# Cross-attention and experts on one core: the projections' normed units turned by DMA as half floats, and one block for projections and attention

## The chip, the cores and the metric

The kernel runs on one core of a Trainium2 chip. The metric is the device time of one execution in microseconds (us); the kernel before was run three times, and the median counts. TensorE does the matmuls and writes PSUM; ScalarE, VectorE and GpSimd do the elementwise work (GpSimd on SBUF only); SyncE and ScalarE issue the DMAs.

## The reference, cut to what matters

```python
x = x + cross_attention(layernorm(x), ctx)      # x (2, 512, 1024), ctx (2, 1024, 1024)
x = x + experts(layernorm(x))

def cross_attention(lat, ctx):
    kv = concatenate([ctx, lat], axis=1)        # 1536 tokens per batch
    q = rms_norm((lat @ Wq) per head, q_norm_w) # 32 heads of 128
    k = rms_norm((kv @ Wk) per head, k_norm_w)  # 8 heads, each for 4 query heads
    v = kv @ Wv
    return softmax(q k^T / sqrt(128)) v @ Wo
# experts: router, top 16 of 64, softmax gates, two low-rank products
```

All values are float32. The kernel keeps that accuracy by splitting each operand into a high part, rounded to the matmul's format (fp32r), and a low rest, and doing three matmuls for each product (`split_matmul`, L51 to L53: high x high, high x low, low x high).

## The kernel before, in words

Three stages follow each other: `projections`, `attention`, `experts`. The change touches the first, the start of the second, and how the two are joined.

**Projections.** For each of two batches there are 80 units of work: 24 key units (2 column chunks of 512, which are 4 heads, by 12 token tiles of 128), 24 value units, and 32 query units (8 chunks by 4 token tiles). A unit is 24 matmuls of 128x512 into one of four PSUM banks `ps_u`. Key and query units are normed per head: ScalarE squares (L366), VectorE sums (L474), scales and adds epsilon (L477), ScalarE takes the root (L370), VectorE takes the reciprocal (L482) and multiplies (L485) into `kn`. Then TensorE turns the four 128x128 blocks (L281) into `ps_t`, one unit later; ScalarE copies out the high part (L375 for keys, L380 for queries with the norm weights as a scale), VectorE the rest (L492, L497), and ScalarE issues two DMAs of 256 KB that store them in HBM (L385, L387). Value units go out from `ps_u` directly (L410, L513).

The context pieces and weight pieces (1 MB each, two staging buffers) are loaded by SyncE (L169). The first three are split by ScalarE and VectorE (L354, L465), all others by GpSimd alone: a conversion (L217) and one subtraction (L219) of 128x2048. The x rows are normed over tokens on VectorE (L529 to L543), turned on TensorE (L308) into `ps_x` and split (L418, L520) into `kvx_hi` and `kvx_lo`. `SPREAD_AT` and `NORM_AT` say after which unit each of the token tiles is handled. Both batches run through one hardware loop (`Fori`), keys, values, queries, with an inner loop over pairs of query chunks.

**Attention.** It is a block of its own: its engines wait for all stores of the projections (`stores_done`). The first keys, queries and values are loaded by `Loads.first`, issued by SyncE at the end of the projections' program. Per tile of 128 query rows it makes three score products, takes the maximum (VectorE), the exponential (ScalarE), and writes the probabilities as two half-float rows in `rows` (two buffers), high and rest, which SyncE turns by DMA (L908) into `pt`; GpSimd converts them back (L980, L982) for the second product. `acc`, the residual, is loaded at its start by one DMA (L951) on SyncE's queue, which waits for all stores first.

**Experts** come last; they matter here only as rows in which GpSimd and VectorE work at the same time (L1302, L1468).

Each engine runs its instructions in program order, and waits on semaphores; DMAs of one queue are issued in its engine's order.

Of the kernel before, what the change touches and what calls it, by code (L numbers as in the profile page):

```python
# [26 lines left out]
NB = 2  # L27
# [28 lines left out]
def projections(nc, x, ctx_t, w_kvq, q_norm, k_norm, ident, xt, arena_a, arena_b, loads, s_st, k_s, v_s, q_s):  # L56
# [9 lines left out]
    UNITS = 2 * NKV * KT + NQC * QT  # L66
    NORMS = NKV * KT + NQC * QT
    OUTS = UNITS
    ITEMS = CP + WP * (2 * NKV + NQC)
    K_UNITS = NKV * KT  # L70
    V_UNITS = NKV * KT


    NORM_AT = {0: 0, 1: 1, 3: 2, 4: 3}
    SPREAD_AT = {2: 0, 3: 1, 5: 2, 6: 3}

    with ExitStack() as ctx:
# [3 lines left out]
        def sem(name):  # L81
            return ctx.enter_context(nc.semaphore(name))

        kvc_hi = arena_a[:, :].rearrange("p (j t) -> p j t", j=DC)
# [6 lines left out]

        sq = sb("sq", [P, CW])
        kn = sb("kn", [P, 2, CW])
        e_hi = sb("e_hi", [P, 2, CW], F32R)
# [7 lines left out]
        ps_u = ctx.enter_context(nc.psum_tensor("ps_u", [P, 4, CW], F32))  # L102
        ps_t = ctx.enter_context(nc.psum_tensor("ps_t", [P, 2, CW], F32))
# [5 lines left out]
        s_fhi = sem("a_fhi")  # L109
# [4 lines left out]
        s_carry = sem("a_carry")  # L114
        s_id = sem("a_id")
        s_unit = sem("a_unit")
        s_sq = sem("a_sq")
        s_ssum = sem("a_ssum")
        s_rs = sem("a_rs")
        s_dv = sem("a_dv")  # L120
        s_var = sem("a_var")
        s_sqrt = sem("a_sqrt")
        s_kn = sem("a_kn")
        s_tr = sem("a_tr")
        s_ehi = sem("a_ehi")
        s_elo = sem("a_elo")

        s_lnv = sem("a_lnv")
        s_lnq = sem("a_lnq")
        s_xn = sem("a_xn")  # L130
# [3 lines left out]
        block = ctx.enter_context(nc.Block())  # L134
# [3 lines left out]
        head_items = [("w", 0, 0), ("c", 0, 0), ("w", 0, 1), ("c", 0, 1), ("c", 0, 2), ("c", 0, 3)]  # L138
        head_items += [("w", ci, p) for ci in range(1, 2 * NKV) for p in range(WP)]
        W_READY = {0: 3, 1: CP + 2 * WP, 2: CP + 3 * WP, 3: CP + 4 * WP}  # L140
        C_READY = [2, 4, 5, 6]
        SHARED = 3

        def out_of_norm(m):

            return m if m < K_UNITS else m + V_UNITS

        def tokens(t):

            if t < SC // P:  # L150
                return kvc_hi, kvc_lo, slice(t * P, (t + 1) * P)
# [554 lines left out]
def attention(nc, stores, loads, wo, x, wr_t, acc, ident, p16, stage, hgw, norm, s_wr):  # L706
# [31 lines left out]
    with ExitStack() as ctx:  # L738
# [394 lines left out]
        def _(dve):  # L1133
# [59 lines left out]
            for k in range(1, KVH + 1):  # L1193
                run(k)
# [336 lines left out]
```

## Time and profile before

| | us |
|---|---|
| three runs | 2684.05, 2676.99, 2684.10; median 2684.05 |
| profiled execution, time and span | 2681.27 and 2679.5 |
| projections, first product to end of last product's unit | 12.96 to 977.77 |
| attention, first scores | 986.12 |
| experts, first instruction on the chain of waits | 2469.21 |
| landing of a key load, a query load, a query store (high, low) of 256 KB | 3.5, 3.2, 2.5 and 2.8 |

Busy times are shares of the span. In the tables of the profile PE is TensorE, PEld its weight loads, DVE VectorE, ACT ScalarE, POOL GpSimd, SP SyncE; a q behind a name is that engine's DMA queue. TensorE's matmuls overlap: the distance between starts is the pace, not the duration. The granted clock is given as a share of full speed.

### The profile page before, as it was taken

How to read it: one execution, taken by the hardware profiler on the slowest of the kernel's cores; microseconds unless marked ns; L12 is line 12 of the kernel's file. 1: busy time of each engine (PE TensorE's matmuls, PEld its weight loads, DVE VectorE, ACT ScalarE, POOL GpSimd, SP SyncE). 2: the span in 40 equal slices, each digit the busy share in tenths (PEclk: the TensorE clock that was granted, in tenths of full speed). 3: DMA queues.
4: the chain of work that ended last, by engine and by line, in shares of the span. 5: the costliest groups of instructions: out<-in, count | busy, mean ns of one | idle time of the engine just before them, and what ended most of it. 6: DMA issues, size and time to landing. Idle time of an engine off the chain costs nothing. (4 is left out here: it accounts for less than half of the span.)

```text
span 2679.5 us, 36400 instructions
## 1 busy us (share of the span) xinstructions
PE 2583.9 (96%) x11392; PEld 2093.4 (78%) x11392; DVE 1623.5 (61%) x2785; ACT 1215.9 (45%) x1908; POOL 1511.3 (56%) x1860
## 2 busy tenths in 40 slices
PE   6999999899999988999999999999999999998999
PEld 5888888688888866788887788887887888886777
DVE  6431244453114447877787777777877787773642
ACT  3211122222112237766666666666666666662210
POOL 4210455531035506877878778778787787783421
PEclk9999999999999999999999999999999999999999
DMA  6443455553445659999999999999999999992411
GB/s 201 137 134 95 149 181 181 159 176 115 124 130 177 223 168 206 225 207 209 223 195 222 208 210 213 213 206 219 194 225 209 207 217 209 210 197 49 140 48 40
DMA packets 1084536, 472.35 MB, mean 176 GB/s; under 512 B 817089, under 2 KB 1005505, under 8 KB 1084353
## 3 DMA queue, kind: packets, MB, share of 16 engines
q1 hardware_dynamic: 912800, 382.04, 64.2%
q10 hardware_dynamic: 171552, 88.10, 11.1%
q8 instruction: 86, 1.41, 0.2%
q14 instruction: 98, 0.79, 0.1%
HBM read 180.62 MB, written 88.08 MB: 100 GB/s over the span
## 5 line engine op out<-in xcount | busy, mean ns | idle before, releaser
L1150 DVE TENSOR_REDUCE mx<-ps_s 128x1 f32<-128x512 f32 x768 | 527.7, 689 | 261.5 <-PE ps_s L53 258.7
L980 POOL TENSOR_SCALAR arena_a<-pt 128x512 fp32r<-128x512 f16 x756 | 467.7, 619 | 373.7 <-PE ps_o L53 293.1
L1095 ACT ACTIVATE ps_s<-ps_s,nm 128x1536 f32<-128x1536 f32 x256 | 387.9, 1515 | 332.1 <-DVE nm L1179 332.1
L1142 DVE SCALAR_TENSOR_TENSOR rows<-ps_s,ri,rows 128x512 f16<-128x512 f32 (+1 forms) x512 | 517.3, 1010 | 18.3 <-ACT rows L1105 17.3
L982 POOL TENSOR_SCALAR arena_b<-pt 128x512 fp32r<-128x512 f16 x768 | 475.5, 619 | 8.1 <-PE ps_o L53 7.1
L1105 ACT ACTIVATE rows<-ps_s,ri 128x512 f16<-128x512 f32 (+1 forms) x512 | 432.7, 897 | 96.7 <-DVE ri L1160 95.8
L217 POOL TENSOR_SCALAR w_hi<-stage_a 128x2048 fp32r<-128x2048 f32 x46 | 88.7, 1929 | 568.9 <-PE ps_u L53 528.4
L51 PE MATMUL ps_s<-arena_a,arena_b 128*128 128x512 f32 x768 | 307.2, 400 | 31.4 <-DVE rows L1142 25.4
L51 PE MATMUL ps_o<-arena_a 128*128 128x512 f32 x768 | 304.5, 396 | 9.9 <-POOL arena_b L982 6.8
L51 PE MATMUL ps_u<-w_hi,kvx_hi 128*128 128x512 f32 x768 | 306.7, 399 | 2.8 <-DVE e_lo L513 2.8
L53 PE MATMUL ps_s<-arena_a,arena_b 128*128 128x512 f32 x768 | 304.4, 396 | 0.0
L52 PE MATMUL ps_o<-arena_b,arena_a 128*128 128x512 f32 x768 | 302.3, 394 | 0.0
L52 PE MATMUL ps_s<-arena_a,arena_b 128*128 128x512 f32 x768 | 302.1, 393 | 0.0
L53 PE MATMUL ps_o<-arena_a 128*128 128x512 f32 x768 | 300.3, 391 | 0.0
L53 PE MATMUL ps_u<-w_hi,kvx_lo 128*128 128x512 f32 x768 | 300.2, 391 | 0.0
L52 PE MATMUL ps_u<-w_lo,kvx_hi 128*128 128x512 f32 x768 | 299.4, 390 | 0.0
L474 DVE TENSOR_REDUCE ss<-sq 128x4 f32<-128x512 f32 x112 | 76.7, 685 | 346.2 <-ACT sq L366 346.2
L366 ACT ACTIVATE sq<-ps_u 128x512 f32<-128x512 f32 x112 | 67.0, 598 | 385.6 <-PE ps_u L53 385.5
L1048 PE MATMUL ps_m<-wo_hi,arena_b 128*128 128x512 f32 x624 | 225.4, 393 | 1.9 <-DVE acc L1174 1.7
L51 PE MATMUL ps_u<-w_hi,arena_a 128*128 128x512 f32 x512 | 205.3, 401 | 19.5 <-DVE arena_b L465 13.0
L219 POOL TENSOR_TENSOR w_lo<-stage_a,w_hi 128x2048 fp32r<-128x2048 f32 x46 | 212.2, 4612 | 3.8
L51 PEld LDWEIGHTS ps_s<-arena_a,arena_b 128*128 128x128 f32 x768 | 145.4, 189 | 81.7 <-DVE rows L1142 44.0
(147 smaller groups left out, 4426.8 us busy)
## 6 DMA issues: line engine op xcount, KB each, us to landing
stage_a<-in_w_kvq SPq DMA_DIRECT2D x48, 1024.0 KB, 5.9
q_hi_s<-e_hi ACTq DMA_DIRECT2D x64, 256.0 KB, 2.5
q_lo_s<-e_lo ACTq DMA_DIRECT2D x64, 256.0 KB, 2.8
arena_b<-q_hi_s SPq DMA_DIRECT2D x64, 256.0 KB, 3.2
arena_b<-q_lo_s SPq DMA_DIRECT2D x64, 256.0 KB, 3.2
w_raw<-in_wo SPq DMA_DIRECT2D x64, 256.0 KB, 3.7
k_hi_s<-e_hi ACTq DMA_DIRECT2D x48, 256.0 KB, 2.4
k_lo_s<-e_lo ACTq DMA_DIRECT2D x48, 256.0 KB, 2.8
```

The lines of the kernel that those rows point to most:

```text
L51: nc.tensor.matmul(out, w_hi, x_hi, start=start, stop=False)
L52: nc.tensor.matmul(out, w_hi, x_lo, start=False, stop=False)
L53: return nc.tensor.matmul(out, w_lo, x_hi, start=False, stop=stop)
L217: nc.gpsimd.tensor_scalar(hi, raw, 1.0, 1.0, ALU.mult, ALU.mult).then_inc(s_hi, 1)
L219: nc.gpsimd.tensor_tensor(lo, raw, hi.bitcast(F32), ALU.subtract).then_inc(s_lo, 1)
L980: nc.gpsimd.tensor_scalar(pt_hi[:, y % 2, :], pt16[:, n % 2, j, :], 1.0, 1.0, ALU.mult, ALU.mult).then_inc(s_chi, 1)
L982: nc.gpsimd.tensor_scalar(pt_lo[:, y % 2, :], pt16[:, n % 2, KT + j, :], 1.0, 1.0, ALU.mult, ALU.mult).then_inc(s_clo, 1)
L1048: last = nc.tensor.matmul(wo_bank(k, b, u), o_half[:, qs], w_half[:, h, ws], start=z == 0, stop=z == NP - 1)
L1095: nc.scalar.activation(whole, whole, ACT.Exp, bias=nm[:, t % 2:t % 2 + 1], accum_out=rs[:, t % 2, 0:1]).then_inc(s_exp, 1)
L1105: nc.scalar.activation(p16[:, t % 2, 0, part.start * CW:part.stop * CW], ps_s[:, t % 2, part, :].rearrange("p c q -> p (c q)"), ACT.Copy, ...
L1142: nc.vector.scalar_tensor_tensor(p16[:, t % 2, 1, part.start * CW:part.stop * CW], ps_s[:, t % 2, part, :].rearrange("p c q -> p (c q)"), ...
L1150: nc.vector.reduce_max(mx[:, t % 2, i:i + 1], ps_s[:, t % 2, chunks(t // QT, t % QT)[i], :], AX.X)\
```

## The change

- Key and query units are no longer turned by TensorE. ScalarE copies `kn`, now scaled by 2^12, into half floats (`n16`, two slots), GpSimd subtracts to get the rest as half floats, and SyncE turns both halves (128x1024) with one DMA into `t16` (three slots). ScalarE takes the high output from there; for keys VectorE copies the low part, for queries it makes it from both halves with two scaled operations. This output comes three units behind its product (`LAG_E`), where it was one behind before.
- `ps_t` is gone and `ps_u` has six banks. Square writes into `kn` itself.
- Epsilon and the division by 128 go into ScalarE's root as bias and scale, for the heads' norm and the tokens' norm; the VectorE operations L477 and L537 are gone.
- ScalarE makes the high parts of all pieces, in halves; GpSimd makes the low parts in four subtractions of a quarter each.
- The loops are written out. The context of batch 1 is split during the queries of batch 0. In batch 1 the order is keys, queries, values, with the values of context tokens first, so that the first loads of the attention are issued eight units before the end.
- Projections and attention are one block. TensorE, ScalarE and VectorE no longer wait for the stores; the first scores wait for the banks' last outputs. SyncE (before `acc`) and GpSimd still wait for all stores.

```diff
+    RU = 6
+    LAG_E = 3
+    LO_PARTS = 4
+    SPECIAL = 3
+    SCALE = 2.0 ** 12
...
+        xt = rows[:, 0:2 * D].rearrange("p (r d) -> p r d", r=2)
+        n16 = rows[:, 2 * D:3 * D].bitcast(F16).rearrange("p (r h c) -> p r h c", r=2, h=2)
...
+        t16 = sb("t16", [P, 3, 2 * HPC, P], F16)
...
-        ps_u = ctx.enter_context(nc.psum_tensor("ps_u", [P, 4, CW], F32))
-        ps_t = ctx.enter_context(nc.psum_tensor("ps_t", [P, 2, CW], F32))
+        eps = sb("eps_a", [P, 2])
+        ps_u = ctx.enter_context(nc.psum_tensor("ps_u", [P, RU, CW], F32))
...
+        UNITS = []
+        for b in range(NB):
+            base = b * (2 * NKV + NQC)
+            keys = [(b, "k", c, t, base + c) for c in range(NKV) for t in range(KT)]
+            if b < NB - 1:
+                UNITS += keys + [(b, "v", c, t, base + NKV + c) for c in range(NKV) for t in range(KT)]
+                UNITS += [(b, "q", c, CT + t, base + 2 * NKV + c) for c in range(NQC) for t in range(QT)]
+            else:
+                UNITS += keys + [(b, "q", c, CT + t, base + NKV + c) for c in range(NQC) for t in range(QT)]
+                for half in (range(CT), range(CT, KT)):
+                    UNITS += [(b, "v", c, t, base + NKV + NQC + c) for c in range(NKV) for t in half]
...
+        NORM_AT = {0: 0, 2: 1, 5: 2, 7: 3, B1 - 6: 4, B1 - 4: 5, B1 + 1: 6, B1 + 3: 7}
+        SPREAD_AT = {2: 0, 4: 1, 7: 2, 9: 3, B1 - 2: 4, B1: 5, B1 + 3: 6, B1 + 5: 7}
+        ITEMS = [("w", 0, 0, -1), ("c", 0, 0, -1), ("w", 0, 1, -1), ("c", 0, 1, 0), ("c", 0, 2, 1), ("c", 0, 3, 3),
+                 ("w", 1, 0, 5), ("w", 1, 1, 6)]
+        CTX_WITH = [2 * NKV + 1 + 2 * p for p in range(CP)]
+        for c in range(2, NCHUNK):
+            ITEMS += [("w", c, p, FINAL[c - 2] + p) for p in range(WP)]
+            if c in CTX_WITH:
+                ITEMS.append(("c", 1, CTX_WITH.index(c), FINAL[c - 2] + 3))
...
+        LOAD_AT = {}
+        for i in range(2, len(ITEMS)):
+            LOAD_AT.setdefault(ITEMS[i - 2][3] + 1, []).append(i)
...
+                if i >= 2:
+                    wait_split(sp, i - 2)
+                sp.dma_start(stage[:, i % 2, :].rearrange("p (j n) -> p j n", j=src.shape[1]),
+                             src).then_inc(s_stage[i % 2], 16)
...
+            for s in range(1, NU + 1):
+                for i in LOAD_AT.get(s, []):
+                    load(i)
+                if s - 1 in NTH:
+                    n = NTH[s - 1]
+                    sp.wait_ge(s_l16, n + 1)
+                    if n >= 3:
+                        sp.wait_ge(s_elo, OUT[NORMED[n - 3]] + 1)
+                    sp.dma_start(t16[:, n % 3, :, :], n16[:, n % 2, :, :].rearrange("p h c -> p (h c)"),
+                                 transpose=True).then_inc(s_turn[n % 3], 16)
+                if s == ARENA_LEFT + 1:
+                    sp.wait_ge(s_unit, ARENA_LEFT + 1)
+                    loads.first(sp)
...
-                nc.gpsimd.tensor_scalar(hi, raw, 1.0, 1.0, ALU.mult, ALU.mult).then_inc(s_hi, 1)
-                pool.wait_ge(s_hi, done)
-                nc.gpsimd.tensor_tensor(lo, raw, hi.bitcast(F32), ALU.subtract).then_inc(s_lo, 1)
...
+            def split_lo(i):
+                hi, lo = split_target(i)
+                pool.wait_ge(s_hi, 2 * (i + 1))
+                for rws in cut(hi, LO_PARTS):
+                    nc.gpsimd.tensor_tensor(lo[:, rws, :], raw_of(i, hi)[:, rws, :], hi[:, rws, :].bitcast(F32),
+                                            ALU.subtract).then_inc(s_lo, 1)
+            for s in range(NU + 1):
...
+                if s - 1 in NTH:
+                    n = NTH[s - 1]
+                    pool.wait_ge(s_h16, n + 1)
+                    nc.gpsimd.tensor_tensor(n16[:, n % 2, 1, :], kn[:, n % 2, :], n16[:, n % 2, 0, :], ALU.subtract)\
+                        .then_inc(s_l16, 1)
+                for i in SPLIT_AT.get(s, []):
+                    if i not in early:
+                        split_lo(i)
...
+                    elif u and u == FIRST[ch] and j % WROWS == 0:
+                        wait_split(pe, READY["w", ch, j // WROWS])
...
-                pe.wait_ge(s_elo, free)
-                for h in range(HPC):
-                    last = nc.tensor.transpose(ps_t[:, m % 2, h * P:(h + 1) * P],
-                                               kn[:, m % 2, h * P:(h + 1) * P], ident[:, :])
-                last.then_inc(s_tr, 1)
...
+                if u >= RU:
+                    if u - RU in NTH:
+                        pe.wait_ge(s_kn, NTH[u - RU] + 1)
+                        pe.wait_ge(s_elo, OUT[u - RU] + 1)
+                product(u)
...
+                if kind == "w" and n >= 2:
+                    act.wait_ge(s_unit, FINAL[n - 2] + 1)
+                if kind == "c" and n:
+                    act.wait_ge(s_unit, CTX_LEFT + 1)
+                for rws in cut(hi, 2):
+                    nc.scalar.activation(hi[:, rws, :], raw_of(i, hi)[:, rws, :], ACT.Copy).then_inc(s_hi, 1)
...
+            def place_free(o):
+                if o >= 2:
+                    act.wait_ge(s_st[o % 2], 32 * (o // 2))
...
+                n = NTH[u]
+                act.wait_ge(s_turn[n % 3], turned(n))
+                src = t16[:, n % 3, 0:HPC, :].rearrange("p h t -> p (h t)")
...
+                else:
+                    nc.scalar.activation(e_hi[:, o % 2, :], src, ACT.Copy, scale=wqs[:, 0:1]).then_inc(s_ehi, 1)
...
+            for s in range(NU + LAG_E + 1):
+                if s in NTH:
+                    n = NTH[s]
+                    act.wait_ge(s_unit, s + 1)
+                    if n >= 2:
+                        act.wait_ge(s_l16, n - 1)
+                    nc.scalar.activation(kn[:, n % 2, :], ps_u[:, s % RU, :], ACT.Square).then_inc(s_sq, 1)
+                if s - 1 in NTH:
+                    n = NTH[s - 1]
+                    act.wait_ge(s_kn, n + 1)
+                    if n >= 2:
+                        act.wait_ge(s_turn[(n - 2) % 3], turned(n - 2))
+                    nc.scalar.activation(n16[:, n % 2, 0, :], kn[:, n % 2, :], ACT.Copy).then_inc(s_h16, 1)
+                for u in out_of(s - 1):
+                    store(u, 1)
+                if s - LAG_E in NTH:
+                    out_hi(s - LAG_E)
+                if s in NTH:
+                    n = NTH[s]
+                    act.wait_ge(s_ssum, n + 1)
+                    nc.scalar.activation(ss[:, n % 2, 1, :], ss[:, n % 2, 0, :], ACT.Sqrt, bias=eps[:, 0:1],
+                                         scale=1.0 / (DH * SCALE * SCALE)).then_inc(s_sqrt, 1)
+                for i in SPLIT_AT.get(s, []):
+                    if i not in early:
+                        split_hi(i)
+                if s - LAG_E in NTH:
+                    store(s - LAG_E, 0)
+                if s < NU and s not in NTH:
+                    out_hi(s)
+                    store(s, 0)
...
+                    act.wait_ge(s_lnv, tt + 1)
+                    nc.scalar.activation(ln_r[:, tt % 2, 0:1], ln_mv[:, tt % 2, 1:2], ACT.Sqrt, bias=eps[:, 1:2])\
+                        .then_inc(s_lnq, 1)
...
+            def variance(u):
+                n = NTH[u]
+                dve.wait_ge(s_sq, n + 1)
+                nc.vector.tensor_reduce(ss[:, n % 2, 0, :], kn[:, n % 2, :].rearrange("p (h d) -> p h d", h=HPC),
                                         AX.X, ALU.add).then_inc(s_ssum, 1)
...
+            def normed(u):
+                n = NTH[u]
+                dve.wait_ge(s_sqrt, n + 1)
+                nc.vector.reciprocal(ss[:, n % 2, 2, :], ss[:, n % 2, 1, :]).then_inc(s_rs, 1)
+                dve.wait_ge(s_rs, n + 1)
+                nc.vector.tensor_tensor(kn[:, n % 2, :].rearrange("p (h d) -> p h d", h=HPC),
+                                        ps_u[:, u % RU, :].rearrange("p (h d) -> p h d", h=HPC),
+                                        ss[:, n % 2, 2, :].rearrange("p (h a) -> p h a", a=1).to_broadcast([P, HPC, DH]),
                                         ALU.mult).then_inc(s_kn, 1)
...
+            def out_lo(u):
+                o, kind = OUT[u], UNITS[u][1]
+                dve.wait_ge(s_ehi, o + 1)
+                if kind == "v":
+                    nc.vector.tensor_tensor(e_lo[:, o % 2, :], ps_u[:, u % RU, :], e_hi[:, o % 2, :].bitcast(F32),
+                                            ALU.subtract).then_inc(s_elo, 1)
+                    return
+                n = NTH[u]
+                t_hi, t_lo = (t16[:, n % 3, h * HPC:(h + 1) * HPC, :].rearrange("p h t -> p (h t)") for h in range(2))
+                if kind == "k":
+                    nc.vector.tensor_copy(e_lo[:, o % 2, :], t_lo).then_inc(s_elo, 1)
+                    return
+                nc.vector.scalar_tensor_tensor(e_lo[:, o % 2, :].bitcast(F32), t_hi, wqs[:, 0:1],
+                                               e_hi[:, o % 2, :].bitcast(F32), ALU.mult, ALU.subtract).then_inc(s_rest, 1)
+                dve.wait_ge(s_rest, sum(1 for m in NORMED[:n + 1] if UNITS[m][1] == "q"))
+                nc.vector.scalar_tensor_tensor(e_lo[:, o % 2, :], t_lo, wqs[:, 0:1], e_lo[:, o % 2, :].bitcast(F32),
+                                               ALU.mult, ALU.add).then_inc(s_elo, 1)
...
+                if s in NTH:
+                    variance(s)
+                if s - LAG_E in NTH:
+                    out_lo(s - LAG_E)
+                if s in NTH:
+                    normed(s)
+                elif s < NU:
+                    out_lo(s)
...
+    total = [sum(1 for o in OUT.values() if o % 2 == h) for h in range(2)]
+    banks = {u % RU: OUT[u] + 1 for u in range(NU - RU, NU)}
+    return [(s_st[h], 32 * total[h]) for h in range(2)], banks, (sync, gpsimd, tensor, scalar, vector)
...
             pe.sem_inc(s_wo, NB * N_WO)
-            stores_done(pe)
...
+                        if isinstance(k, int) and k == 0 and t < 2:
+                            pe.wait_ge(loads.s_elo, banks[t * NCH + c])
...
-            stores_done(act)
...
+        stores, banks, first = projections(nc, outer, x_rows, ctx_t, w_kvq, q_norm, k_norm, ident, rows, arena_a,
+                                           arena_b, loads, s_st, k_s, v_s, q_s)
...
+            second = attention(nc, outer, stores, banks, small, loads, wo, x_rows, wr_t, acc, ident, p16, stage, hgw,
+                               norm, s_wr)
+            with nc.Block() as block:
+                @block.sync
+                def _(sp):
+                    first[0](sp)
+                    second[0](sp)
```

## Rows read from the trace of the kernel before

**Rows 1.** the page's first part: busy us, share of the span, instructions

```profile
PE 2583.9 (96%) x11392; PEld 2093.4 (78%) x11392; DVE 1623.5 (61%) x2785; ACT 1215.9 (45%) x1908; POOL 1511.3 (56%) x1860
```

**Rows 2.** two stretches: PE, PEld, DVE, ACT, POOL busy; clock; DMA; GB/s.

```profile
400.00:500.00 100.00, 95.92 (x456) 79.10 (x454) 47.53 (x83) 23.48 (x51) 65.40 (x21) 1.00 0.61 189
...
1100.00:2400.00 1300.00, 1284.70 (x5559) 1045.29 (x5560) 1031.47 (x1738) 875.16 (x1274) 1012.30 (x1569) 1.00 1.03 211
```

**Rows 3.** TensorE's timeline, projections: start, duration, operation [idle before].

```profile
179.44 0.60 PE L281 MATMUL ps_t<-ident,kn 128*128 128x128 f32 x4
...
306.60 0.50 PE L51 MATMUL ps_u<-w_hi,kvx_hi 128*128 128x512 f32 x1 [1.41 <-DVE e_lo L513]
...
317.63 0.60 PE L281 MATMUL ps_t<-ident,kn 128*128 128x128 f32 x4
...
495.33 0.60 PE L281 MATMUL ps_t<-ident,kn 128*128 128x128 f32 x4
```

**Rows 4.** TensorE's timeline at the three gaps.

```profile
29.92 1.11 PE L281 MATMUL ps_t<-ident,kn 128*128 128x128 f32 x4 [2.81 <-DVE kn L485]
30.68 0.78 PE L51 MATMUL ps_u<-w_hi,arena_a 128*128 128x512 f32 x1
...
507.73 0.76 PE L51 MATMUL ps_u<-w_hi,arena_a 128*128 128x512 f32 x1 [5.39 <-issue]
...
508.72 0.63 PE L53 MATMUL ps_u<-w_hi,arena_b 128*128 128x512 f32 x1
...
977.77 0.60 PE L281 MATMUL ps_t<-ident,kn 128*128 128x128 f32 x4
...
986.12 0.76 PE L51 MATMUL ps_s<-arena_a,arena_b 128*128 128x512 f32 x1 [4.28 <-DMA q_lo_s<-e_lo]
```

**Rows 5.** waits of TensorE up to 1100 us: total, times, longest.

```profile
PE ps_t L281 <- DVE kn L485: 14.1, 5, 5.3
...
PE ps_x L308 <- DVE kvx_lo L520: 3.6, 3, 1.4
```

**Rows 6.** instructions by line up to 1100 us: busy us, mean ns.

```profile
L219 POOL TENSOR_TENSOR w_lo<-stage_a,w_hi 128x2048 fp32r<-128x2048 f32 x46 | 212.2, 4612 | 3.8
...
L474 DVE TENSOR_REDUCE ss<-sq 128x4 f32<-128x512 f32 x112 | 76.7, 685 | 346.2 <-ACT sq L366 346.2
...
L366 ACT ACTIVATE sq<-ps_u 128x512 f32<-128x512 f32 x112 | 67.0, 598 | 385.6 <-PE ps_u L53 385.5
...
L497 DVE SCALAR_TENSOR_TENSOR e_lo<-ps_t,wqs,e_hi 128x512 fp32r<-128x512 f32 x64 | 47.7, 746 | 3.7 <-ACT e_hi L380 3.7
...
L380 ACT ACTIVATE e_hi<-ps_t,wqs 128x512 fp32r<-128x512 f32 x64 | 43.7, 683 | 5.3 <-PE ps_t L281 4.7 <-DMA q_lo_s<-e_lo 0.5
...
L1001 POOL TENSOR_TENSOR wo_lo<-w_raw,wo_hi 128x512 fp32r<-128x512 f32 x4 | 5.1, 1280 | 0.3
```

**Rows 7.** the timeline of all engines: two pieces at the start, one issue.

```profile
16.25 2.00 ACT L354 ACTIVATE w_hi<-stage_a 128x1024 fp32r<-128x1024 f32 x2 [3.75 <-DMA stage_a<-in_w_kvq]
...
21.94 1.92 POOL L217 TENSOR_SCALAR arena_a<-stage_a 128x2048 fp32r<-128x2048 f32 x1 [20.38 <-DMA stage_a<-in_ctx_t]
...
444.55 0.46 ACTq L387 DMA_DIRECT2D q_lo_s<-e_lo  x1
```

**Rows 8.** GpSimd's and VectorE's timelines in the experts.

```profile
2502.41 3.19 POOL L1302 TENSOR_TENSOR a_lo<-rows,a_hi 128x1024 fp32r<-128x1024 f32 x1
...
2515.42 2.40 POOL L1302 TENSOR_TENSOR a_lo<-rows,a_hi 128x1024 fp32r<-128x1024 f32 x1
...
2515.55 2.82 DVE L1468 TENSOR_TENSOR arena_b<-rows,arena_b 128x512 fp32r<-128x512 f32 x1 [0.70 <-ACT arena_b L1393]
```

**Rows 9.** DMA issues of the run: count, KB each, median us to landing.

```profile
stage_a<-in_w_kvq SPq DMA_DIRECT2D x48, 1024.0 KB, 5.9
...
pt<-rows SPq DMA_TRANSPOSE x512, 4.1
...
acc<-in_x SPq DMA_DIRECT2D x1, 4096.0 KB, 12.8
```

More of the change, by code:

```diff
@@ L203, in _, with raw_of, cut, wait_split @@
-        @block.gpsimd
-        def _(pool):
-            pool.sem_inc(s_lo, ITEMS)
+        def raw_of(i, like):
+            return stage[:, i % 2, :].rearrange("p (j n) -> p j n", j=like.shape[1])
+        def cut(piece, parts):
+            n = piece.shape[1] // parts
+            return [slice(h * n, (h + 1) * n) for h in range(parts)]
+        def wait_split(eng, i):
+            if i < SPECIAL:
+                eng.wait_ge(s_flo, 2 * (i + 1))
+            else:
+                eng.wait_ge(s_lo, LO_PARTS * (i + 1 - SPECIAL))
@@ L357, in _ @@
+            for i in range(SPECIAL):
+                split_hi(i)
             act.wait_ge(s_w, 32)
-            act.mul(wqs[:, 1:2], wn[:, 0:1], float(DH) ** -0.5).then_inc(s_wqs, 1)
+            act.mul(wqs[:, 1:2], wn[:, 0:1], float(DH) ** -0.5 / (SCALE * SCALE)).then_inc(s_wqs, 1)
             act.wait_ge(s_wqs, 1)
@@ L703, in first, with attention @@
             self.value(eng, 0, 0, m)
-def attention(nc, stores, loads, wo, x, wr_t, acc, ident, p16, stage, hgw, norm, s_wr):
+def attention(nc, sems, stores, banks, small, loads, wo, x, wr_t, acc, ident, p16, stage, hgw, norm, s_wr):
     NCH = SK // CW
@@ L1006, in _, with tensor @@
                 run(k)
-        @block.tensor
-        def _(pe):
+        def tensor(pe):
             pe.sem_inc(s_score, BODY)
@@ L1502, in cross_attention_and_experts, with _ @@
             s_wr = ctx.enter_context(nc.semaphore("c_wr"))
-            attention(nc, stores, loads, wo, x_rows, wr_t, acc, ident, p16, stage, hgw, norm, s_wr)
+            second = attention(nc, outer, stores, banks, small, loads, wo, x_rows, wr_t, acc, ident, p16, stage, hgw,
[5 more added lines that the diff above has]
+                    second[0](sp)
+                @block.gpsimd
+                def _(pool):
+                    first[1](pool)
+                    second[1](pool)
+                @block.tensor
+                def _(pe):
+                    first[2](pe)
+                    second[2](pe)
+                @block.scalar
+                def _(act):
+                    first[3](act)
+                    second[3](act)
+                @block.vector
+                def _(dve):
+                    first[4](dve)
+                    second[4](dve)
             experts(nc, a_t, b_r, acc, ident, stage, hgw, arena_b, norm, s_wr, out_rows)
```

564 lines of the change are left out of this document (194 added, 370 removed).

## The prediction

> **What bounds the kernel now.** I read the page's busy times first [rows 1]: TensorE is busy 96% of the span. So only work taken off TensorE, or gaps closed in front of it, can shorten the run. The view by stretches comes next [rows 2]: in the attention TensorE is 98.8% busy (1284.70 of 1300 us) while the DMA share is 1.03. The change leaves that work alone; what it can win lies in the projections, before 986 us.
>
> TensorE's timeline gives the pace there [rows 3]. From 317.63 to 495.33 lie 30 query units, 5.923 us each, each with 24 matmuls and 4 transposes. From 179.44 to 317.63 lie 25 products, one group of transposes and a wait of 1.41 us: (138.19 - 0.47 - 1.41) / 25 = 5.45 us for a unit without transposes. A normed unit's transposes cost 5.92 - 5.45 = 0.47 us. The same view shows the gaps [rows 4]: at the start (transposes at 29.92, third product at 30.68), between the batches (last regular transposes at 495.33, next product at 507.73), and before the attention (last product ended at 977.77, first scores at 986.12). The list of waits sums what is spread out [rows 5].
>
> **What is taken away.**
> - 112 normed units lose their transposes: 112 x 0.47 = 52.6 us.
> - Waits inside the projections: rows 5 has 14.1 us in five waits of transposes for their normed unit; three of them, the 2.81 at 29.92, the longest of 5.3 and another 2.8, lie in the gaps below, and 3 us are left, with 3.6 for the x rows and twice 1.4 where values turn to queries [rows 3]: 9 us. The new product waits for a bank six units old, not four, and for no transposes. The waits for x rows lose their cause too: their places are spread over more units.
> - Between the batches: context of batch 1 is now split during the queries of batch 0, so the 12.4 us from 495.33 to 507.73 go, less the two groups of transposes in them (counted above): 11.5 us.
> - Before the attention: with values last, the first keys and queries are loaded during the last eight products, 8 x 5.45 = 44 us for loads that land in 3 to 4. The 8.35 us gap goes, less two groups counted above: 7.4 us. Its bank waits cost nothing: the first scores need the banks of units 156 to 158, and unit 159 covers their two halves.
> - Start: third product. The second context piece landed at 21.94 [rows 7]. ScalarE's two halves (1.0 us each) and four GpSimd subtractions (1.28 each) make it ready at 21.9 + 2.0 + 5.2 = 29.1, against 30.68: 1.5 us.
> - Clock: after such gaps a matmul lasted 0.63 us, not 0.39 (508.72 in rows 4); with a few slow matmuls behind two gaps fewer I take 3 us, an estimate.
>
> Sum: 52.6 + 9 + 11.5 + 7.4 + 1.5 + 3 = 85 us.
>
> **What is added, and what hides it.** The pace to keep is 5.45 us a query unit.
> - ScalarE: Square 0.60, the copy to half floats (not in the trace; bounds 0.60, Square, and 0.68, the scaled copy; I take 0.60, as it scales nothing), the scaled copy out 0.68, root 0.20, two DMA issues of 0.46 each at most, and one half piece (1.0 us) a unit on average [rows 6, 7]: 4.0 us, and 5.0 in a unit that splits a whole piece. It fits. Epsilon in the root takes a small VectorE operation off the chain at nothing for TensorE, which waits for none of it.
> - VectorE: sum 0.69, reciprocal 0.17, a product of the same size 0.69, two scaled combinations of 0.75 [rows 6]: 3.05 us.
> - GpSimd: it gives the high parts to ScalarE (1.9 us a piece), its low part in quarters costs 4 x 1.28 where it took 4.61 [rows 6], and each normed unit adds one subtraction with half floats. That one is not in the trace; bounds 0.48 (a quarter of the 1.92 us that one input of four times the size took in rows 7) and 1.28 (L1001, same size, two float inputs). I take 1.28, the same operation.
> - Here lies the charge against the change. At 2515.55 VectorE's subtraction with both inputs in SBUF lasted 2.82 us, where it needs 0.69: it ended 0.55 us after GpSimd's subtraction of 2515.42 had ended. The other way round GpSimd's 2.40 us became 3.19 at 2502.41 [rows 8]. The new query outputs are two VectorE operations a unit whose inputs all lie in SBUF; before, one input was PSUM. In batch 0's queries (32 units) GpSimd has 16 weight and 4 context pieces: 80 quarters + 32 units = 112 operations x 1.28 = 143 us, and if each of 64 VectorE operations holds it up for 0.75, 191 us in all, against 32 x 5.45 = 174. In batch 1, without context: 123 + 48 = 171 of 174. So a backlog of up to 17 us can grow in batch 0. It meets slack: the second half of a weight piece is needed some 8 us after it would be ready, and TensorE runs up to five units ahead of a normed product. I take 4 us lost, ends 0 and 10.
>   The Trainium skill states this rule on its page "SBUF — State Buffer", section "Who interferes with whom": a VectorE instruction with two SBUF inputs and a GpSimd instruction that reads SBUF exclude each other for the whole instruction. By that rule every pair above that meets in time pays, which is the 17 us end; this trace agrees (2.82 for 0.69).
> - DMA: a turn of 128x1536 half floats lands in 4.1 us [rows 9]; the new one has two thirds of that. Capacity: the attention's share of 1.03 carries two such turns per 5.7 us (512 of them in some 1,470 us) with its loads, so at most 5.9 us of the 16 engines for 3072 columns, 1.96 for 1024. In the queries the share is now 0.61 of 5.92 us; at 5.45 us it is 0.66 + 1.96/5.45 = 1.02 at most, no more than the attention bears with TensorE at 98.8%. Cost nothing; if the turns are late, ScalarE is late, and TensorE has five units of cover.
> - SyncE issues each turn behind loads that wait for GpSimd's quarters; the turn needs GpSimd's later work anyway, so that adds the load's transfer only. It is in the loop priced under the rivals.
> - Merged block: `acc` (4 MB, 12.8 us [rows 9]) still waits for the last stores, which now end some 5 us after the first scores instead of before them. The first probability turns queue behind it; the row buffers have two slots. Between 0 and 5 us, I take 2.
>
> Net: 85 - 4 - 2 = 79 us. The profiled execution took 2681.3 us (span 2679.5), so 2602; the runs shown have a median 2.8 us above it and a lowest 4.3 below. I say **2603 us**.
>
> **Rivals.**
> 1. *Another engine sets the pace of the queries.* GpSimd's 17 us come through, and VectorE, made to wait 1.28 before each of its two locked operations, needs 3.05 + 2.56 = 5.6 us a unit: 64 x 0.16 = 10 more. With 4 of these already in the sum that is 23 us, 2626; if the old pace of 5.92 stays in all 64, 64 x 0.47 = 30, 2633. For it: rows 8, and ScalarE's 5.0 in splitting units. Against: in half of the units GpSimd has one short operation only, and the banks cover a backlog. 22%.
> 2. *Slower: the loop of the two half-float slots.* A unit's copy to half floats waits for the turn of the unit two before. That loop is copy 0.6 + subtraction 1.28 + issue 0.4 + a piece in GpSimd's way (5.1, every other unit: 2.6) + landing L, and it has two units' time. It is hidden while it is under 10.9, so L under 6.0. To lose the 79 us in 64 query units it must reach 2 x (5.45 + 1.23) = 13.4, so L = 8.5 us on average decides. For it: half of the turns queue behind a 1 MB load (5.9 us to landing, so up to 10 for them). Against: an unhindered turn needs about 3 to 4, and most of a load's 5.9 is latency that the next transfer shares. At L = 9 the loop is 13.9, 64 x 1.5 = 96 us lost, 2699. 5%; between, L of 7 to 8.5, 3%, around 2665.
> 3. *It doesn't do what it says:* the pace stays 5.92 in all 112 normed units and the gap before the attention opens again behind `acc`: 85 - 52.6 - 7.4 - 6 = 19 us, 2662, or nothing at all, 2681. 2%.
>
> **How the numbers follow.** Forecast 68%, its own range 2590 (nothing lost, lowest run as base) to 2616 (10 and 5 us lost). Adding most of rival 1 gives 2590 to 2638 at 8 in 10. A measurement here can tell about 0.3%, 8 us, from no change. Faster: 68 + 22 + 3 and a part of the third, 94%; within 0.3%: 1%; slower: 5%.
>
> **What would show it.** Right: units in the query stretch 5.45 us apart on TensorE with no group of transposes; product after product around 500 us; scores within 1 us of the last product, at about 902 us; the attention as long as before. Rival 1 shows as TensorE waiting on GpSimd's low weights or on VectorE's normed product, with VectorE's combinations at 1.5 to 2 us instead of 0.75; rival 2 as ScalarE waiting for the turn's DMA in most units and that wait passed on to TensorE. The forecast is wrong if the half-float subtraction costs well over 1.28 us, or if the turn's landing is over 6.

## The result and the profile after

The changed kernel took 2639.8 us (median of four runs, 2632.4 to 2641.4) against 2681.4 before: ratio 0.984, 95% interval 0.982 to 0.987. It is faster by 42 us where 79 were forecast. That is 24 us above the forecast's own range (2590 to 2616) and 2 us above the wider one, which took in most of rival 1 (to 2638). The profiled execution was the fastest of the four: 2632.4 us, span 2630.6. Where the 7 us between it and the median went, no profile shows.

The busy times of the page, which answer to [rows 1]:

```profile
PE 2537.3 (96%) x10944; PEld 2046.0 (78%) x10944; DVE 1685.0 (64%) x2729; ACT 1376.8 (52%) x2123; POOL 1598.8 (61%) x2080
```

GpSimd is at 61% of the span, ScalarE at 52%: neither is full. TensorE's timeline at the end of the projections, which answers to [rows 4], and an instruction 20 us into attention:

```profile
935.94 0.39 PE L53 MATMUL ps_u<-w_hi,kvx_lo 128*128 128x512 f32 x1
937.63 0.47 PE L51 MATMUL ps_s<-arena_a,arena_b 128*128 128x512 f32 x1 [1.30 <-DVEq L1099]
...
957.81 0.47 PE L51 MATMUL ps_s<-arena_a,arena_b 128*128 128x512 f32 x1 [4.60 <-DVE rows L1103]
```

The gap before the first scores is closed. They start at 937.63 where "about 902" was forecast (986.1 - 85 + 4 = 905 by the forecast's own sum). The profiled execution misses its 2602 by 30 us, so the whole miss is there already. From first score to end it is 2630.6 - 937.6 = 1693.0 us, before 1693.4 (2679.5 - 986.1).

Three stretches of the projections, by engine (columns: busy us and instructions, granted clock, DMA share, GB/s):

```profile
36.00:330.00 294.00, 292.01 (x1294) 240.15 (x1293) 101.21 (x161) 98.08 (x175) 106.93 (x85) 1.00 0.67 173
330.00:500.00 170.00, 157.14 (x675) 128.09 (x674) 114.66 (x152) 88.91 (x152) 128.75 (x94) 0.97 0.93 231
...
700.00:810.00 110.00, 101.88 (x430) 82.30 (x430) 66.16 (x87) 49.77 (x87) 74.93 (x56) 0.97 0.86 211
```

Keys, values and the first queries run at full pace. The loss lies in 330:500 and 700:810, the two stretches of queries in which new weights are split. GpSimd is 76% and 68% busy there (128.75 of 170, 74.93 of 110), and TensorE stands idle for 12.9 and 8.1 us. TensorE's waits between 28 and 900 us:

```profile
PE ps_u L51 <- POOL w_lo L275: 17.5, 9, 3.2
PE ps_x L326 <- DVE kvx_lo L512: 3.4, 1, 3.4
PE ps_x L326 <- DVE rows L497: 3.1, 3, 1.8
PE ps_u L51 <- POOL arena_b L275: 1.9, 1, 1.9
```

The low halves of the weights come late, about once for each block of four query units. Behind three of these nine waits, and behind the one of 3.4 us for the x rows, the clock falls too: in the lines below, 0.23 us from matmul to matmul becomes 0.43 (the lower of its two levels, 1.2 for 2.4 GHz), and stays so until 432.4. Behind the other six it stays up.

```profile
424.67 0.39 PE L52 MATMUL ps_u<-w_lo,kvx_hi 128*128 128x512 f32 x1
424.89 0.39 PE L53 MATMUL ps_u<-w_hi,kvx_lo 128*128 128x512 f32 x1
428.48 0.50 PE L51 MATMUL ps_u<-w_hi,kvx_hi 128*128 128x512 f32 x1 [3.20 <-POOL w_lo L275]
...
429.39 0.63 PE L51 MATMUL ps_u<-w_hi,kvx_hi 128*128 128x512 f32 x1
429.82 0.63 PE L52 MATMUL ps_u<-w_lo,kvx_hi 128*128 128x512 f32 x1
```

Why they are late is read on ScalarE and GpSimd. ScalarE's timeline in the first of these blocks (L408 Square, L414 half-float copy, L372 output copy, L422 root, L344 high halves):

```profile
397.39 0.60 ACT L408 ACTIVATE kn<-ps_u 128x512 f32<-128x512 f32 x1 [3.18 <-POOL rows L285]
397.88 0.62 ACT L414 ACTIVATE rows<-kn 128x512 f16<-128x512 f32 x1
...
404.37 0.60 ACT L408 ACTIVATE kn<-ps_u 128x512 f32<-128x512 f32 x1 [5.07 <-POOL rows L285]
...
406.19 1.99 ACT L344 ACTIVATE arena_a<-stage_a 128x1024 fp32r<-128x1024 f32 x2
408.09 0.58 ACT L408 ACTIVATE kn<-ps_u 128x512 f32<-128x512 f32 x1
411.62 0.63 ACT L414 ACTIVATE rows<-kn 128x512 f16<-128x512 f32 x1 [2.96 <-DMA t<-rows]
```

GpSimd's in the same stretch (L275 quarters, L285 half-float subtraction):

```profile
397.26 5.89 POOL L275 TENSOR_TENSOR w_lo<-stage_a,w_hi 128x512 fp32r<-128x512 f32 x4
403.12 1.16 POOL L285 TENSOR_TENSOR rows<-kn,rows 128x512 f16<-128x512 f32 x1
405.56 1.17 POOL L285 TENSOR_TENSOR rows<-kn,rows 128x512 f16<-128x512 f32 x1 [1.28 <-ACT rows L414]
408.26 5.12 POOL L275 TENSOR_TENSOR arena_b<-stage_a,arena_a 128x512 fp32r<-128x512 f32 x4 [1.52 <-ACT arena_a L344]
```

The half-float copy of 397.88 is done at 398.50, but its subtraction starts at 403.12, behind four quarters. The Square two units on needs that `kn` slot and waits 5.07 us. The next high halves stand behind it on ScalarE, and GpSimd then waits 1.52 us for them. So 7 us pass between two Squares (397.39 to 404.37) where a unit has 5.45. GpSimd works all through them (5.9 us of quarters, 1.16 of subtraction); in the step behind, where it could catch up, it stands idle for 1.28 and 1.52 us. A second wait, at 411.62, is for the turn of two units before. These two waits of ScalarE, summed over 28 to 940 us (total, times, longest):

```profile
ACT kn L408 <- POOL rows L285: 135.2, 44, 5.3
...
ACT rows L414 <- DMA t<-rows: 59.5, 20, 5.5
```

How long turns take, from issue to landing, over all 112 of them (in 330:500 and in 700:810 alone the median is 6.4):

```profile
DMA to landing us min/median/max: 3.0/6.0/11.3
```

### The profile page after: what moved, and what is told of

Read it like the earlier page. It is cut to its first block and busy times, and to the rows that moved or that the text cites. A ratio compares the mean times of both kernels' runs of the same rounds, so it can differ in the third digit from the quotient of the medians.

```text
span 2630.6 us, 34054 instructions
## 1 busy us (share of the span) xinstructions
PE 2537.3 (96%) x10944; PEld 2046.0 (78%) x10944; DVE 1685.0 (64%) x2729; ACT 1376.8 (52%) x2123; POOL 1598.8 (61%) x2080
## 5 line engine op out<-in xcount | busy, mean ns | idle before, releaser
L1111 DVE TENSOR_REDUCE small<-ps_s 128x1 f32<-128x512 f32 x768 | 527.3, 688 | 254.5 <-PE ps_s L53 252.6
L1058 ACT ACTIVATE ps_s<-ps_s,small 128x1536 f32<-128x1536 f32 x256 | 387.9, 1515 | 327.0 <-DVE small L1140 327.0
L1103 DVE SCALAR_TENSOR_TENSOR rows<-ps_s,small,rows 128x512 f16<-128x512 f32 (+1 forms) x512 | 517.8, 1011 | 23.3 <-ACT rows L1068 18.2
L1068 ACT ACTIVATE rows<-ps_s,small 128x512 f16<-128x512 f32 (+1 forms) x512 | 433.0, 898 | 100.2 <-DVE small L1121 95.2
L275 POOL TENSOR_TENSOR w_lo<-stage_a,w_hi 128x512 fp32r<-128x512 f32 x184 | 263.1, 1462 | 139.0 <-ACT w_hi L344 139.0
L285 POOL TENSOR_TENSOR rows<-kn,rows 128x512 f16<-128x512 f32 x112 | 132.2, 1181 | 229.1 <-ACT rows L414 229.1
L52 PE MATMUL ps_u<-w_lo,arena_a 128*128 128x512 f32 x512 | 202.6, 396 | 0.0
L53 PE MATMUL ps_u<-w_hi,arena_b 128*128 128x512 f32 x512 | 201.3, 393 | 0.0
```

The costliest lines, as they stand in the source:

```text
L52: nc.tensor.matmul(out, w_hi, x_lo, start=False, stop=False)
L53: return nc.tensor.matmul(out, w_lo, x_hi, start=False, stop=stop)
L275: nc.gpsimd.tensor_tensor(lo[:, rws, :], raw_of(i, hi)[:, rws, :], hi[:, rws, :].bitcast(F32), ALU.subtract).then_inc(s_lo, 1)
L285: nc.gpsimd.tensor_tensor(n16[:, n % 2, 1, :], kn[:, n % 2, :], n16[:, n % 2, 0, :], ALU.subtract)\
L1058: nc.scalar.activation(whole, whole, ACT.Exp, bias=nm[:, t % 2:t % 2 + 1], accum_out=rs[:, t % 2, 0:1]).then_inc(s_exp, 1)
L1068: nc.scalar.activation(p16[:, t % 2, 0, part.start * CW:part.stop * CW], ps_s[:, t % 2, part, :].rearrange("p c q -> p (c q)"), ACT.Copy, ...
```

## The experiments

The *order* theory: a loop runs from ScalarE to GpSimd, to the turn on SyncE's queue and back, through buffers of two or three slots, and in units that split weights it takes longer than the units have, because of what stands in front of the small operations on each engine's list. Its rivals: the lock of VectorE and GpSimd sets the pace (*lock*); the turns land late behind weight loads (*queue*). "Back" counts from the changed kernel's median of 2639.8 us, whose four runs lie 9 us apart; a difference of up to some 6 us is no more than these runs can tell from nothing.

**x1**, the lock alone taken away:

```diff
-  ... scalar_tensor_tensor(e_lo, t_hi, wqs, e_hi, mult, subtract); (e_lo, t_lo, wqs, e_lo, mult, add)
+  ... scalar_tensor_tensor(e_lo, t_hi, wqs, ps_x[:, 0], mult, subtract); (e_lo, t_lo, wqs, ps_x[:, 1], mult, add)
```

> The second SBUF operand of VectorE's two operations on a query's low part comes from PSUM instead (its content is not the query's, so the low part of the queries is wrong; every instruction, shape and wait stays). Order theory (Square waits for GpSimd's half-float subtraction of two units before, which stands behind four quarters): the quarters fall from 1.46 to about 1.28 us, which takes 0.7 of the 7 us from a step with quarters; 5 to 10 us faster than the changed kernel, TensorE's waits for low weights halved. Lock theory (VectorE and GpSimd exclude each other, and that sets the pace): 20 us or more faster, the waits gone. Queue theory (the turn stands behind a weight load on SyncE's queue): within 3 us of the changed kernel.

2612.9 us, 27 back. VectorE's two operations took 0.748 us each where they had 1.165 and 1.250, the weights' quarters 1.33 where they had 1.49 (means of 260:940). TensorE's waits for low weights fell from 17.5 to 3.9. The lock is real and large: by its number this run speaks for the lock theory (20 us or more) and against the order theory (5 to 10). But ScalarE's waits of the loop went on, 101 us for the half-float subtraction in that stretch where they had 121. Whether the lock costs by itself or through the loop, x4, x7 and x14 have to tell.

**x2**, half of GpSimd's quarters left out:

```diff
-  for rws in cut(hi, LO_PARTS): subtract -> s_lo + 1
+  for rws in cut(hi, LO_PARTS)[:2]: subtract -> s_lo + 2     # pieces 8 and later
```

> From the ninth piece on GpSimd computes two of the four quarters of each piece, so half of the low weights are left as they were. Order theory: the subtraction of a step stands behind 2.9 us instead of 5.9, the ring of 7 us falls to 4.1, and nearly all of the 38 us of excess comes back: 2605 to 2612 us. Lock theory: half of the collisions go, 5 to 15 us. Queue theory: the loads are issued 3 us earlier but the turns stay behind them: 0 to 8 us, with ScalarE's half-float copy still waiting for the turn.

2600.5 us, below the order theory's 2605 to 2612, with first scores at 903.2: the forecast's sum of gains comes out. But this run takes work, lock and loop away together, so it doesn't say which of them was the loss.

**x3**, SyncE's turn ahead of the load; **x4**, that and the half-float subtraction between the quarters; **x5**, only the latter:

```diff
 x3, x4  SyncE, step s:   -  load(i); turn(s-1)
                          +  turn(s-1); load(i)
 x4, x5  GpSimd, step s:  -  rest(s-1); quarters 0 1 2 3 of s
                          +  rest(s-1); quarters 2 3 of s-1; quarters 0 1 of s
```

> SyncE issues the turn of a step ahead of that step's weight load instead of behind it; nothing else moves. Queue theory: the turn's landing falls from 6.0 to about 4 us, ScalarE's half-float copy no longer waits for it, 15 to 30 us faster. Order theory: the load goes out 1 to 3 us later, its landing is not what is waited for; within 5 us of the changed kernel, Square still waiting 3 to 5 us for GpSimd.

> As x3, and on GpSimd the half-float subtraction stands between the second and the third quarter of a piece instead of behind the fourth; all work is there. Order theory: Square waits for 2.9 us of quarters less, the ring of 7 us falls under the 5.45 of a unit, and 20 to 35 us come back against the changed kernel: 2605 to 2620 us. Lock theory: within 4 us of the changed kernel. Queue theory: as x3 and no more.

> The half-float subtraction stands between the second and the third quarter as in x4, but SyncE keeps the weight load ahead of the turn. The load now waits for quarters that come after the subtraction, so the turn goes out 3 us later and behind a load again. Order theory (the half-float subtraction stands too late on GpSimd): at least two thirds of x4's 35 us, 2605 to 2617 us. Queue theory (what x4 won came with the turn ahead of the load, x3 being held back by something else): 2630 us or more.

x3 2635.2 us: the median landing fell to 4.3 us as the queue theory had it, and 5 us came back, which these runs can't tell from nothing, not 15 to 30; ScalarE now waited 27.8 us for later loads. x4 2604.6: 35 us back, as the order theory had it and neither rival, with all the work in place and the lock hardly changed (weights' quarters 1.42 us for 1.49, the half-float subtraction 1.37 for 1.18). x5 2665.5, 26 us *slower* than the changed kernel. That lies within the queue theory's "2630 us or more", but neither theory had a loss. By the edit, the load waits for the last two quarters, and the turn, behind the load on SyncE, waits with it; ScalarE's half-float copy waited 118 us for turns where it had 60, TensorE 37 for weights. An order on one engine's list is only as good as the list of the next one in the loop.

**x6**, **x9**, **x10**, **x13**, **x14** open the loop's waits one by one and together:

```diff
 x6       Square -> kn[n%2], waits rest(n-2)      =>  Square -> sq; the normed product waits rest(n-2)
 x9       turn reads n16; copy(n) waits turn(n-2) =>  turn reads a constant; copy(n) waits rest(n-2)
 x13      outputs read t16, wait turn(n)          =>  outputs read a constant, no wait
 x10 = x6 + x9      x14 = x6 + x9 + x13
```

> The squares go to a slot of their own (half precision, so the mean square is a little less exact); the wait for GpSimd's half-float subtraction of two units before moves from ScalarE's Square to VectorE's normed product. GpSimd's order, the quarters and the lock stay. Order theory: ScalarE gets to the high half of the next weights and to the copies without that wait, the ring opens by about one unit; 15 to 30 us faster than the changed kernel, 2610 to 2625 us. Lock theory: within 5 us of the changed kernel.

> The turn of a unit away from the token rows reads a constant tile instead of the half-float slot (so what is turned isn't the unit), and ScalarE's half-float copy no longer waits for the turn of two units before; every transfer, its size, its place on SyncE's queue and all other waits stay. Theory of the turn's slot (half-float copy, GpSimd's subtraction behind 5.9 us of quarters, 6 us of landing, next half-float copy of that slot): 20 to 35 us faster than the changed kernel. Theory of the square's slot (Square waits for the subtraction): within 6 us, Square's wait still there. Both slots together: 5 to 15 us, Square's wait grows as the other one goes.

> x9 and the slot of x6 for the squares together. If the rings through the two-slot buffers are what makes a step with quarters 7 us: nearly all comes back, 2603 to 2612 us, though GpSimd's order, its 1.49 us quarters and the landing of 6 us are those of the changed kernel. If the chain of the weights themselves (quarters, next load, its landing, next high half) is too long: 2625 us or more, and TensorE's waits for low weights stay.

> Away from the token rows the outputs are copied from a constant tile instead of the turned unit, and neither ScalarE nor VectorE waits for the turn there (what is stored isn't the unit); every turn is still sent, SyncE's order is kept. Theory of the turn's landing (ScalarE's output copy three units later waits for it, ahead of the next high half): 10 to 25 us faster than the changed kernel. Theory of the two slots: within 5 us, since Square and the half-float copy wait as before.

> x10 and x13 together: Square, the half-float copy and the output copy wait no longer for GpSimd's subtraction or for the turn; GpSimd's order, its quarters, all transfers and SyncE's order are those of the changed kernel. If these three waits are the whole of the loss: 2602 to 2610 us, no wait of TensorE for low weights. If the chain of the weights (quarters, load, landing, high half) is too long by itself: 2618 us or more.

x6 2637.4 us (2 back), x9 2629.5 (10), x10 2625.7 (14), x13 2634.7 (5): each alone is worth little (x6 and x13 no more than these runs can tell from nothing), and x6 refuted the theory as I had it, in which Square's wait was the loop. In x6 Square waits for GpSimd no more, but the half-float copy now waits 149 us for turns; in x10 the output copy waits 74 us for them, and TensorE still 15 us for low weights, as the theory of the weights' own chain had it (2625 us or more); x14 refutes that one. Two of x10's lines, on ScalarE:

```profile
725.75 0.72 ACT L373 ACTIVATE e_hi<-t,wn 128x512 fp32r<-128x512 f16 x1 [2.93 <-DMA t<-kvx_hi]
...
732.99 0.73 ACT L373 ACTIVATE e_hi<-t,wn 128x512 fp32r<-128x512 f16 x1 [3.00 <-DMA t<-kvx_hi]
```

x14 takes all three off, away from the token rows: 2605.8 us, 34 back, within the 2602 to 2610 expected if these waits are the whole loss. TensorE's waits in it between 28 and 900 us, then GpSimd's quarters in 330:500, then the median landing of its turns:

```profile
PE ps_x L328 <- DVE rows L511: 4.3, 1, 4.3
PE ps_x L328 <- DVE kvx_lo L526: 3.0, 1, 3.0
PE ps_u L51 <- POOL arena_b L277: 1.3, 1, 1.3
```

```profile
L277 POOL TENSOR_TENSOR w_lo<-stage_a,w_hi 128x512 fp32r<-128x512 f32 x56 | 82.1, 1497 | 8.6 <-ACT w_hi L346 8.6
```

```profile
t<-kvx_hi SPq DMA_TRANSPOSE x78, 6.1
```

No wait for low weights is left, though the quarters still take 1.5 us under the lock and the turns still land after 6.1. Lock and landing cost here only as parts of a loop that is too long.

**x7**, one subtraction a piece again (`LO_PARTS` 4 to 1); **x11**, that with x3; **x12**, x4 with two halves for four quarters:

> GpSimd subtracts the low weights of a piece in one instruction again (4.6 us in the kernel before) instead of four. Order theory: the half-float subtraction stands behind 4.6 to 5 us instead of 5.9, 5 to 15 us faster than the changed kernel. Lock theory: VectorE's two operations on a query's low part now wait for up to 4.6 us in place of 1.4; VectorE becomes late, 10 us or more slower than the changed kernel.

> x7 and x3 together: one subtraction of a piece on GpSimd, and the turn ahead of the load. If the 4.8 us of one instruction are short enough by themselves, the turn's order adds nothing: 2608 to 2614 us. If the remaining loss of x7 is the turn's landing: 2602 to 2608 us.

> x4 with two subtractions of 2.4 us instead of four of 1.4: the half-float subtraction stands between the two, the turn ahead of the load. Order theory: the same as x4 or 1 to 3 us better, 2600 to 2605 us, since GpSimd has 1 us less to do in a step. Lock theory: VectorE waits longer for each half, 2606 to 2615 us.

x7 2612.0 us: 28 back by undoing one part of the change, more than the order theory's 5 to 15 and against the lock theory's loss. GpSimd's and VectorE's lines of x7 in 330:500:

```profile
L275 POOL TENSOR_TENSOR w_lo<-stage_a,w_hi 128x2048 fp32r<-128x2048 f32 x14 | 68.7, 4904 | 8.7 <-ACT w_hi L344 8.7
...
L484 DVE SCALAR_TENSOR_TENSOR e_lo<-t,wqs,e_hi 128x512 f32<-128x512 f16 x28 | 59.8, 2134 | 19.7 <-ACT e_hi L372 19.6
```

VectorE's first operation takes 2.13 us where it took 1.18, as the lock theory said, and the kernel is faster all the same: VectorE has room, while a piece holds up the loop for 4.9 us and not 6. x11 came out at 2618.0, slower than x7 and outside both forecasts. In it ScalarE's high halves wait 20.1 us for the loads, now behind the turns, where x7 has 2.6, and TensorE waits 6.6 us for low weights where x7 has 2.0. x12 is the fastest with all work in place, as the order theory had it: 2601.9 us, ratio to before 0.971 (0.969 to 0.973). Two stretches of x12, as shown of the changed kernel above:

```profile
330.00:500.00 170.00, 169.65 (x760) 140.22 (x759) 135.69 (x176) 96.44 (x166) 134.21 (x66) 1.00 1.00 260
700.00:810.00 110.00, 110.00 (x485) 90.83 (x484) 68.96 (x86) 48.60 (x82) 66.05 (x33) 1.00 0.87 228
```

TensorE starts 85 and 55 matmuls more than in the changed kernel: 140 x 0.227 = 32 us, the whole difference between the two profiled executions (2630.6 - 2598.9 = 31.7). Its first scores:

```profile
906.26 0.47 PE L51 MATMUL ps_s<-arena_a,arena_b 128*128 128x512 f32 x1 [1.30 <-DVEq L1106]
```

**x15** and **x16**, the outputs four or two units behind (`LAG_E` 3 to 4 or 2):

> The outputs go four units behind the products instead of three; nothing else moves (the turn of a unit then waits for the output of three units before, one step later). Theory of the turn's landing: 5 to 20 us faster than the changed kernel. Theory that engines' sums decide: no change, within 4 us. If the turned tile's three slots now hold the turn back: slower, by up to 20 us.

> The outputs go two units behind instead of three. Theory of the turn's landing: the output copy waits 5 us longer in every step with a load, 30 us or more slower than the changed kernel, 2670 us or above. Theory that engines' sums decide: no change, within 4 us.

x15 2630.7 us, 9 back, at the edge of what these runs can tell. x16 2696.7, 57 us slower than the changed kernel and slower than before (1.006, 1.004 to 1.008), as the theory of the turn's landing had it. ScalarE's and TensorE's waits in x16, 36 to 936 us:

```profile
ACT e_hi L372 <- DMA t<-rows: 145.1, 49, 6.1
...
PE ps_u L51 <- POOL w_lo L275: 46.9, 15, 6.0
```

The output copy's wait for the turn is there in 49 of 64 query units, and TensorE's wait for weights is 2.7 times as long as in the changed kernel.

**x8** puts the wait for all stores back on three engines; **x17** is x12 with the load of `acc` behind attention's first turns:

```diff
 x8    pe, act, dve, first in attention:  + stores_done(...)
 x17   SyncE:  - acc load; run(0)         + run(0) with the acc load at WO_FROM - 12
```

> TensorE, ScalarE and VectorE wait for all stores of the projections again before attention; nothing else differs from the changed kernel. If the gap before attention is worth what the prediction gave it: 7 to 8 us slower than the changed kernel, 2646 to 2648 us, the gap again between the last product and the first score. If something behind it (the loads of keys, the additions' array) sets the start anyway: within 3 us.

> x12, and SyncE loads the additions' array well into attention instead of ahead of attention's first turns. If that load is what held the first turns of attention (a wait of 4.6 us of TensorE in the changed kernel): 2 to 4 us faster than x12, 2597 to 2600 us. If its 4 MB only meet other turns later: as x12, 2600 to 2604 us.

x8 2637.6 us: no loss. Its gap (last product to first score) is back, and shorter than before:

```profile
939.88 0.39 PE L53 MATMUL ps_u<-w_hi,kvx_lo 128*128 128x512 f32 x1
944.29 0.71 PE L51 MATMUL ps_s<-arena_a,arena_b 128*128 128x512 f32 x1 [4.02 <-DMA v_lo_s<-e_lo]
```

but its attention is 3.0 us shorter (2634.3 - 944.3 = 1690.0, against 1693.0). In the changed kernel SyncE issues `acc` 3 us after the first scores, ahead of the first probability turns:

```profile
940.80 0.39 SPq L917 DMA_DIRECT2D acc<-in_x  x1
944.77 19.03 SPq L874 DMA_TRANSPOSE pt<-rows  x7
```

and TensorE waits 4.60 us at 957.81. From the first scores to the first second product the changed kernel takes 33.0 us (to 970.68), where before took 30.2 and x8 takes 30.4. x17 moved that load to 998.5: this stretch falls to 28.3 us, from 32.8 in x12, so the load is what holds it up. But x17 came out at 2605.8, no better than x12: TensorE's longest wait for probabilities is then 7.8 us, at 1016.91, where by the edit the 4 MB meet other turns.

## Why the prediction was wrong, step by step

*Right:* no transposes of normed units are left, and the quiet stretches run at 5.45 us a unit. The gap between the batches is gone (two waits of 3.0 and 3.4 us stand close behind, and in x12 none). The third product started at 28.28 (29.1 forecast, 30.68 before). Attention is as long as before. x12 and x14 show the sum of the gains: with the loop opened first scores come at 906.3 and 909.2 for 902, or 905 by the sum.

*Wrong, the step that failed:* "What is added, and what hides it". Each engine's work was summed for a unit. ScalarE's and VectorE's sums lay under 5.45 us; GpSimd's did not with the lock (191 us for 174), and I let that excess fall into slack: "4 us lost, ends 0 and 10". It measured about 32 (x12 against the changed kernel). The sums of work were not what failed: GpSimd is 76% busy in its fullest stretch of the projections, and x4 and x12 lose next to nothing with that work in place. But the engines wait for each other in a ring, and its length was never summed for a unit that splits a piece, only in rival 2 as an average: a piece "every other unit: 2.6", an unhindered landing of "about 3 to 4" and a limit of 6.0. Pieces come in units next to each other, the whole of what is left of a piece stands in front of the subtraction (4.6 us at 398.50 to 403.12), and the median landing in these stretches was 6.4, over the limit that the prediction had named as a sign of being wrong. From the half-float copy of 397.88 to that of 411.62, the next one into the same slot, pass 13.7 us: copy 0.6, 4.6 behind quarters, subtraction 1.2, and 7.3 until the turn has landed. Two units have 10.9. So rival 2 (5% and 3%) named the mechanism, for one of three waits. Its size was off: the changed kernel lies below both its cases, 2665 and 2699, and its sign came only in part: ScalarE's half-float copy waits for turns in 20 of 112 units, not in most.

*Two terms too small.* The quarters: 4 x 1.28 = 5.1 forecast, 5.9 measured, and 4.9 for one instruction (x7); the half microsecond more that quartering was to cost went into the same slack. The landing: about 3 to 4 forecast for a turn without hindrance, 6.0 measured in the median (3.0 at best, 11.3 at worst), and 4.3 in x3, which issues turns ahead of the 1 MB loads. The half-float subtraction was no such term: 1.18 us for 1.28.

*Rival 1* gave nearly the measured time, 2633, but by another road, GpSimd as the bound, so that is chance. GpSimd isn't the bound: x14 and x4 leave its work in place and gain 34 and 35. Its sign came true, TensorE waiting on low weights with VectorE's combinations at 1.2 us, not the 1.5 to 2 it named. The rule cited there, the Trainium skill's "SBUF — State Buffer", section "Who interferes with whom", is borne out by x1 (0.748 us where 1.165 and 1.250 were). The lock's price came in through the loop.

*Waits inside the projections* were to fall by 9 us. Instead 17.5 us of new ones came, for low weights, the x rows' waits grew (3.4 + 3.1 where 3.6 were), and the clock fell behind four of them, where the prediction had counted 3 us of clock as a gain.

*The gap before attention* (7.4 forecast): the timeline shows it closed to 1.3 us. But even with the wait for the stores back (x8) it is only 4.0, and the 2.7 us between are given back in the first turns (33.0 us for 30.4), so the removed wait by itself is worth nothing measurable. The term "Merged block" (2, ends 0 to 5) had this mechanism and about its size.

*Open:* what each of the three waits is worth by itself: 2, 10 and 5 us alone, 34 together, so the parts don't add. And why so little time in the loop is worth so much: 0.7 us a piece less in x1 and 1.1 less in x7 gave 27 and 28 us, where the order theory had 5 to 10 and 5 to 15. That the later loads are x11's loss is not shown: x4 bears 24.0 us of the same wait and gains 35.

## What to carry to other kernels

Engines that hand tiles round in a ring need two sums: each engine's work per unit, and the length of each ring through its slots, in the worst unit and not the mean, with what stands in front on every list it passes. A ring a few us too long showed here as engines that, but for TensorE, are all under 80% busy and all waiting; taking off one wait moved it to the next (x6, x10). First cut what stands in front of the small operation (x12, by order on two engines at once: 38 us); a slot more brought little by itself (x6: 2).

## What was not expected of the hardware

Four quarters cost GpSimd 5.9 us beside a working VectorE, one instruction on the whole piece 4.9 (x7). Without the lock four quarters take 5.3 (x1, 4 x 1.33), so part of the price is the cutting and part the lock. In this order of instructions, cutting to let VectorE in cost more than VectorE's longer waits; with the subtraction between the parts and the turn first (x4, x12) it doesn't. A wait of 3.2 us of TensorE cost more than itself: the 12 steps from the matmul of 428.48 to that of 432.93 took 4.45 us, at 0.227 each 2.7: another 1.7 us.
